# Where GpSimd's sums, the block loads and the statistics of x stand in a two-layer graph kernel

### What is the reference?

```python
def _layernorm(x, axis=-1, eps=1e-5):
    m = jnp.mean(x, axis=axis, keepdims=True)
    v = jnp.var(x, axis=axis, keepdims=True)
    return (x - m) / jnp.sqrt(v + eps)
# layer 0
h = jnp.maximum(_layernorm(x), 0.0)
query = h @ Wq.T + bq; keyt = h @ Wk.T + bk; value = h @ Wv.T + bv
weight = adj * jnp.exp(query @ keyt.T)            # per graph, 256 x 256
weight = weight / jnp.sum(weight, axis=2, keepdims=True)
x = x + weight @ value
# layer 1
h = jnp.maximum(_layernorm(x), 0.0)
A_hat = adj + eye
d = A_hat.sum(axis=-1) ** (-0.5)
x = x + (A_hat * d[:, :, None] * d[:, None, :]) @ (h @ W + b)
```

### Which lines change?

- GpSimd adds the identity to the two diagonal 128 x 128 blocks of `adjt` in place, ScalarE copies it to `hat_hi`, and GpSimd takes the difference for `hat_lo`; `hat` and `eye` are gone.
- GpSimd's four sums of hT of the next graph come ahead of its work on `rs_x` and `xb`; the differences `ht_sum_lo` move to the next step, behind `hat_lo`. ScalarE's copies `ht_sum_hi` stand between the two exponentials.
- The blocks of h are loaded ahead of `x_in` and `xb`, and VectorE's transposes of them come ahead of the value sums.
- The mean and variance of x come from two passes on ScalarE (a copy and a square, each with a sum over the row) and three small operations of VectorE, in place of `bn_stats` and `bn_aggr`.
- `x1b` is computed in two halves, behind the first and the second `h1_lo`; `bn_stats` of `x1` follows each half of it; the copy `d` is a multiplication by one.

```diff
@@ -98,8 +97,8 @@
-        st_x, st_1 = sb("st_x", [P, NT, 6]), sb("st_1", [P, NT, 6])
-        mv_x, mv_1 = sb("mv_x", [P, NT, 2]), sb("mv_1", [P, NT, 2])
+        x_sum, neg_mean, x_square = sb("x_sum", [P, NT]), sb("neg_mean", [P, NT]), sb("x_square", [P, NT])
+        st_1, mv_1 = sb("st_1", [P, NT, 6]), sb("mv_1", [P, NT, 2])
         ve_x, ve_1 = sb("ve_x", [P, NT]), sb("ve_1", [P, NT])
@@ -228,6 +227,11 @@
                     sp.dma_start(h_dram.rearrange("(t p) d -> p t d", p=P), h[:]).then_inc(h_stored, 16)
+                if prev and ahead:
+                    sp.wait_ge(h_stored, (this - 1) * 16)
+                    if older:
+                        sp.wait_ge(ht_ready[1], this)
+                    load_h_blocks(sp)
                 if second:
@@ -239,11 +243,6 @@
                     sp.dma_start(xb[:], x_this.rearrange("(t p d) -> p t d", p=P, d=D)).then_inc(xb_loaded, 16)
-                if prev and ahead:
-                    sp.wait_ge(h_stored, (this - 1) * 16)
-                    if older:
-                        sp.wait_ge(ht_ready[1], this)
-                    load_h_blocks(sp)
                 if main:
@@ -270,15 +269,12 @@
             pool.memset(ident[:], 0.0)
-            pool.memset(eye[:], 0.0).then_inc(ident_zero, 1)
+            pool.memset(minus_half[:], -0.5).then_inc(ident_zero, 1)
             pool.wait_ge(ident_zero, 1)
...
                                base=0, pattern=[[-1, P]], channel_multiplier=1).then_inc(ident_ready, 1)
-            pool.affine_select(out=eye[:], in_=eye[:], compare_op=ALU.not_equal, fill=1.0, base=0,
-                               pattern=[[P, NT], [-1, N]], channel_multiplier=1)
-            pool.memset(minus_half[:], -0.5).then_inc(ident_ready, 1)
             pool.wait_ge(consts_ready, 1)
-            pool.wait_ge(ident_ready, 2)
+            pool.wait_ge(ident_ready, 1)
@@ -304,16 +300,19 @@
                     pool.wait_ge(adjt_ready, this - 1)
-                    pool.wait_ge(p_lo_ready[1], this - 1)
+                    pool.wait_ge(p_ready[1], this - 1)
                     if main:
                         pool.wait_ge(ht_lo_ready[1], this)
+                    for t in range(NT):
+                        diagonal = adjt[:, t, t * P:(t + 1) * P]
+                        last = pool.tensor_tensor(diagonal, diagonal, ident[:], ALU.add)
+                    last.then_inc(hat_ready, 1)
+                    pool.wait_ge(hat_hi_ready, this - 1)
                     if older:
                         pool.wait_ge(z_done[1], this - 2)
-                    pool.tensor_tensor(hat_hi[:], adjt[:], eye[:], ALU.add).then_inc(hat_hi_ready, 1)
-                    pool.tensor_tensor(hat[:], adjt[:], eye[:], ALU.add).then_inc(hat_ready, 1)
-                    pool.wait_ge(hat_ready, this - 1)
-                    pool.tensor_tensor(hat_lo[:], hat[:], hat_hi[:].bitcast(fp32), ALU.subtract).then_inc(hat_lo_ready, 1)
-
+                    pool.tensor_tensor(hat_lo[:], adjt[:], hat_hi[:].bitcast(fp32), ALU.subtract).then_inc(hat_lo_ready, 1)
+                    if main:
+                        ht_sums_low(this)
                     pool.wait_ge(ve_1_done, this - 1)
@@ -326,24 +325,27 @@
-                    if not prev:
-                        pool.wait_ge(bias_rows_loaded, 32)
-                    pool.wait_ge(xb_loaded, this * 16)
-                    for t in range(NT):
-                        last = pool.tensor_tensor(xb[:, t, :], xb[:, t, :], bv_row[:], ALU.add)
-                    last.then_inc(xb_ready, 1)
                 if ahead and not main:
...
                     ht_sums_low(this + 1)
+                if main and ahead and prev:
+                    pool.wait_ge(v_done[V3], this)
+                    ht_sums(this + 1)
                 if second:
...
                     pool.tensor_tensor(rs_x[:], ve_x[:], minus_half[:], ALU.pow).then_inc(rs_x_done, 1)
-                if main and ahead:
+                if main:
+                    if not prev:
+                        pool.wait_ge(bias_rows_loaded, 32)
+                    pool.wait_ge(xb_loaded, this * 16)
+                    for t in range(NT):
+                        last = pool.tensor_tensor(xb[:, t, :], xb[:, t, :], bv_row[:], ALU.add)
+                    last.then_inc(xb_ready, 1)
+                if main and ahead and not prev:
                     pool.wait_ge(v_done[V3], this)
                     ht_sums(this + 1)
-                    ht_sums_low(this + 1)
@@ -416,9 +418,31 @@
+            def x_sums(graph):
+                act.wait_ge(x_loaded, graph * 16)
+                for t in range(NT):
+                    last = act.activation(unused_x[:, t, :], x_in[:, t, :], ACT.Copy, accum_out=x_sum[:, t:t + 1])
+                last.then_inc(x_sum_ready, 1)
...
+            def x_squares(graph):
...
+                act.wait_ge(neg_mean_ready, graph)
+                for t in range(NT):
+                    last = act.activation(unused_x[:, t, :], x_in[:, t, :], ACT.Square, bias=neg_mean[:, t:t + 1],
+                                          accum_out=x_square[:, t:t + 1])
+                last.then_inc(x_square_ready, 1)
...
+            def hat_high(this):
+                act.wait_ge(hat_ready, this)
+                act.activation(hat_hi[:], adjt[:], ACT.Copy).then_inc(hat_hi_ready, 1)
...
                     layer_norm_x(this, prev, older)
+                if prev:
+                    if older:
+                        act.wait_ge(z_done[1], this - 2)
+                    hat_high(this - 1)
                 if main:
@@ -435,11 +459,17 @@
                     keep_p5(this)
+                    if second:
+                        x_sums(this + 2)
                     act.wait_ge(v_done[V2], this)
                     act.activation(v_hi[:, 0, 0, 0:HD], ps[:, VA, 0:HD], ACT.Copy).then_inc(v_hi_ready[0], 1)
+                    if second:
+                        x_squares(this + 2)
                     act.wait_ge(v12_ready, this)
...
                 if ahead and not main:
+                    x_sums(this + 1)
+                    x_squares(this + 1)
                     layer_norm_x(this, prev, older)
@@ -460,6 +492,8 @@
                     for t in range(NT):
+                        if ahead and prev and t:
+                            ht_sums_high(this + 1)
                         act.wait_ge(s_done[t], this)
@@ -478,7 +512,8 @@
                                        ACT.Copy).then_inc(ht_hi_ready[j], 1)
-                    ht_sums_high(this + 1)
+                    if not prev:
+                        ht_sums_high(this + 1)
                 if ahead:
@@ -608,25 +643,18 @@
-            def statistics(graph, first=None, second=None):
-
-                dve.wait_ge(x_loaded, graph * 16)
-                for t in range(NT):
-                    last = dve.bn_stats(st_x[:, t, :], x_in[:, t, :])
-                last.then_inc(bn_x_done, 1)
-                dve.wait_ge(bn_x_done, graph)
-                if first:
-                    first()
-                for t in range(NT):
-                    last = dve.bn_aggr(mv_x[:, t, :], st_x[:, t, :])
-                last.then_inc(mv_x_done, 1)
-                dve.wait_ge(mv_x_done, graph)
-                dve.tensor_scalar(ve_x[:], mv_x[:, :, 1], EPS, None, ALU.add).then_inc(ve_x_done, 1)
-                if second:
-                    second()
+            def x_mean(graph):
+                dve.wait_ge(x_sum_ready, graph)
+                dve.tensor_scalar(neg_mean[:], x_sum[:], -1.0 / D, None, ALU.mult).then_inc(neg_mean_ready, 1)
...
+            def x_variance(graph):
+                dve.wait_ge(x_square_ready, graph)
+                dve.tensor_scalar(ve_x[:], x_square[:], 1.0 / D, EPS, ALU.mult, ALU.add).then_inc(ve_x_done, 1)
...
+            def x_shift(graph):
                 dve.wait_ge(rs_x_done, graph)
-                dve.scalar_tensor_tensor(nb_x[:], mv_x[:, :, 0], -1.0, rs_x[:], ALU.mult,
-                                         ALU.mult).then_inc(ln_x_ready, 1)
+                dve.wait_ge(neg_mean_ready, graph)
+                dve.tensor_tensor(nb_x[:], neg_mean[:], rs_x[:], ALU.mult).then_inc(ln_x_ready, 1)
@@ -653,6 +681,10 @@
+            def add_bias(t, this):
+                dve.scalar_tensor_tensor(x1b[:, t, :], b_row[:], sd[:, t:t + 1], x1[:, t, :],
+                                         ALU.mult, ALU.add).then_inc(x1b_ready[t], 1)
@@ -678,7 +709,7 @@
                     dve.wait_ge(bn_1_done, this - 1)
-                    dve.tensor_copy(d[:], dn[:]).then_inc(d_ready, 1)
+                    dve.tensor_scalar(d[:], dn[:], 1.0, None, ALU.mult).then_inc(d_ready, 1)
                     for t in range(NT):
@@ -700,15 +731,24 @@
                                           ALU.subtract).then_inc(h1_lo_ready[t], 1)
+                        if t == 0:
+                            add_bias(0, this - 1)
                 if main and not prev:
...
                     value_u2(this)
```

(58 more changed lines are left out.)

### What does the profiler show before the change?

One profiled execution on the slowest core, in us unless ns is written; L12 is line 12 of the kernel. 1 busy time (PEld: TensorE's weight loads), 2 busy tenths in 40 slices (PEclk: granted clock), 3 DMA queues, 4 the chain that ended last, 5 costly groups with the idle time before them and its releaser, 6 DMA issues.

```text
span 1768.0 us, 37337 instructions
## 1 busy us (share of the span) xinstructions
PE 1661.1 (94%) x12010; PEld 1558.4 (88%) x12010; DVE 1583.7 (90%) x3558; ACT 866.5 (49%) x1875; POOL 985.6 (56%) x970
## 2 busy tenths in 40 slices
PE   8899999999999999999999999999999999999997
PEld 6789899898888888899998888988998988998996
DVE  6889999999989989899999989989999999998995
ACT  3545445454544454454454454445544444554542
POOL 2655555556556556556556555555665655665561
PEclk9999999999999999999999999999999999999998
DMA  5454354354454554544544543544544545545530
GB/s 174 102 118 132 91 148 131 91 143 126 102 139 112 119 137 98 136 134 102 135 133 100 137 133 90 146 120 105 142 123 106 139 110 121 139 114 118 139 97 27
DMA packets 494415, 212.66 MB, mean 120 GB/s; under 512 B 402496, under 2 KB 427072, under 8 KB 494400
## 3 DMA queue, kind: packets, MB, share of 16 engines
q1 hardware_dynamic: 492480, 210.89, 47.2%
q10 hardware_dynamic: 1920, 1.58, 0.3%
HBM read 146.28 MB, written 66.13 MB: 120 GB/s over the span
## 4 chain that ended last, share of the span: by engine, by line
DVE 29%; issue 29%; POOL 24%; ACT 14%; PE 3%; POOLq 1%; DMA 1%; ACTq 0%; DVEq 0%; SPq 0%
DVE late L740 7%; POOL hat L313 5%; POOL hat_hi L312 5%; POOL hat_lo L315 5%; POOL ht_sum_lo L300 4%; DVE ht L638 4%; ACT late L430 4%; ACT h_hi L432 4%; DVE z_lo L734 3%; DVE st_x L615 3%; POOL rs L318 2%; ACT ht_hi L478 2%; ACT ht_sum_hi L401 2%; DVE p L747 2%; POOL xb L333 1%
## 5 line engine op out<-in xcount | busy, mean ns | idle before, releaser
L333 POOL TENSOR_TENSOR xb<-xb,bv_row 128x512 f32<-128x512 f32 x128 | 165.8, 1316 | 292.3 <-DMA xb<-in_x_dram 292.3
L300 POOL TENSOR_TENSOR ht_sum_lo<-ht_sum,ht_sum_hi 128x512 fp32r<-128x512 f32 x128 | 194.2, 1537 | 207.6 <-ACT ht_sum_hi L401 207.5
L797 PE MATMUL ps<-ht_hi,m_hi 128*128 128x256 f32 x1024 | 286.2, 279 | 0.6 <-DVE m_lo L523 0.6
L799 PE MATMUL ps<-ht_lo,m_hi 128*128 128x256 f32 x1024 | 285.8, 279 | 0.0
L800 PE MATMUL ps<-ht_hi,m_lo 128*128 128x256 f32 x1024 | 285.6, 279 | 0.0
L797 PE MATMUL ps<-w_hi,z_hi 128*128 128x512 f32 x512 | 209.0, 408 | 50.9 <-DVE z_lo L734 50.8
L406 ACT ACTIVATE g_hi<-ps,u_col 128x256 fp32r<-128x256 f32 x256 | 106.2, 466 | 203.9 <-PE ps L800 203.9
L800 PE MATMUL ps<-w_hi,z_lo 128*128 128x512 f32 x512 | 204.6, 400 | 0.0
L799 PE MATMUL ps<-w_lo,z_hi 128*128 128x512 f32 x512 | 204.3, 399 | 0.0
L797 PEld LDWEIGHTS ps<-ht_hi,m_hi 128*128 128x128 f32 x1024 | 192.5, 188 | 0.7 <-DVE m_lo L523 0.7
L800 PEld LDWEIGHTS ps<-ht_hi,m_lo 128*128 128x128 f32 x1024 | 192.4, 188 | 0.0
(11 more groups left out here) (146 smaller groups left out, 5773.4 us busy)
## 6 DMA issues: line engine op xcount, KB each, us to landing
x_in<-in_x_dram SPq DMA_DIRECT2D x64, 512.0 KB, 6.7
xb<-in_x_dram SPq DMA_DIRECT2D x64, 512.0 KB, 7.4
out_dram<-late SPq DMA_DIRECT2D x128, 256.0 KB, 2.1
h_scratch<-h SPq DMA_DIRECT2D x62, 512.0 KB, 3.8
h_blocks<-h_scratch SPq DMA_DIRECT2D x248, 128.0 KB, 4.8
adj_in<-in_adj_dram SPq DMA_DIRECT2D x64, 256.0 KB, 2.9
adj_blocks<-in_adj_dram SPq DMA_DIRECT2D x256, 64.0 KB, 2.5
dn_row<-dn_scratch SPq DMA_DIRECT2D x64, 128.0 KB, 2.9
```

The lines of the kernel that those rows point to most:

```text
L300: pool.tensor_tensor(ht_sum_lo[:, pair], ht_sum[:, pair], ht_sum_hi[:, pair].bitcast(fp32), ALU.subtract).then_inc(ht_sum_lo_ready, 1)
L333: last = pool.tensor_tensor(xb[:, t, :], xb[:, t, :], bv_row[:], ALU.add)
L797: pe.matmul(dst, a_hi[:, c, cols], b_hi[:, c, :], start=(first and c == 0), stop=False, skip_group_check=not first)
L799: pe.matmul(dst, a_hi[:, c, cols], b_lo[:, c, :], start=False, stop=False, skip_group_check=not first)
```

### What were the times without the change?

| | before |
|---|---|
| median of 3 runs | 1765.69 us (1755.89 to 1776.26) |
| profiled execution: its time / its span | 1769.79 us / 1768.0 us |
| mean granted TensorE clock | 0.991 of full speed |
| busy, share of the span: TensorE matmul | 1661.1 us, 94% |
| VectorE | 1583.7 us, 90% |
| ScalarE | 866.5 us, 49% |
| GpSimd | 985.6 us, 56% |
| chain that ended last, by engine | DVE 29%, issue 29%, POOL 24%, ACT 14%, PE 3% |
| issue to landing, median: x_in, xb, h store, h_blocks | 6.7, 7.4, 3.8, 4.8 us |

### Faster or slower?

Faster: a run takes 3.2% less time than it did.

The kernel after takes 1708.95 us (median of 4 runs, 1705.20 to 1711.91), beside 1763.25 us for the kernel before in 4 runs (1755.89 to 1776.26). The ratio is 0.9683 with a 95% interval of 0.962 to 0.9747: 3.2% faster.

A forecast was written before the change was run, and what follows sets the result against it. TensorE was taken as the bound, with a floor of 1,677 us. From 1,766 us, 31 and 0.1 x 64 us came off, giving about 1,730; a little added for the transposes' waits on blocks made 1,735 us, range 1,690 to 1,795.

The forecast's parts named there:

- The frame: TensorE sets the 27.0 us a graph; its matmuls idle only 50.9 us of 1,000, in two waits.
- the cause it named for half of the gain: GpSimd trades two of three 1.3 us passes for two quarter-size additions, so rs_1, h1 and v_p1 come earlier: 31 us.
- its two waits: TensorE waits for z_lo before the products with W, 0.88 us a graph, and for v_p1 in the values, 0.49 us.
- The limit of 88 us: What TensorE's waits for z_lo and v_p1 are worth together over 64 graphs.
- the floor: 1,677 us, the least time with TensorE's waits for z_lo and v_p1 gone, unless matmuls get shorter.
- the wait for v_p1: TensorE's wait in the values, 0.49 us a graph, was expected to vanish: 0.49 x 64 = 31 us.
- the ring: Loop of dependences through VectorE, ScalarE and GpSimd, ended by TensorE's waits for z_lo and v_p1; the change shortens it.
- the first wait: TensorE's wait for z_lo before the products with W, 0.88 us a graph; expected to stay near 0.8 us.
- a new owner: ScalarE's four passes over x, 0.8 us each, ahead of z_hi, need x_in, now loaded after h's store and block issues.
- the term for its fall: 0.1 us a graph over 64 graphs, taken off for TensorE's wait for z_lo.
- the likeliest case: y and h come 2 us earlier, the four block issues take about 3 us, x_in lands near the values' end.
- the slow one: Issues stay 6 us, x_in lands 2 us later, z_lo's wait grows 1.5 us a graph: about 1,830 us; slower, 0.22.

### Why was the prediction right, and where its reasons failed?

The prediction was 1,735 us with a range of 1,690 to 1,795 us, faster by over 1% as the likeliest; the kernel took 1,709 us, 3.2% less than before. The frame held; the cause it named for half of the gain did not. Its 31 us for that half came out although the reason given for them was wrong, so the closeness of the number is in part luck.

**The main cause.** The move of x1b (x1 plus the scaled bias, on VectorE) from behind z_lo into VectorE's waits for h1. Alone in the kernel before it gave 2.4% (1,714.2 us beside 1,758.5 us); undone alone in the kernel after, it cost the whole gain (1,780.2 us beside 1,774.2 us for the kernel before). In the kernel before, x1b took 2 x 1,118 ns on VectorE's way to p, p_lo, ht_lo, y and h, work that the next step waits for; behind h1_lo it takes 2 x 744 ns, and VectorE had idled for 0.86 us a graph there. The prediction named this move in half a sentence, among what leaves the stretch ahead of p, and gave it no price.

**Held in the main: TensorE sets the step, and only its two waits can be won.** They went from 1.38 to 0.57 us a graph, which is 0.81 x 64 = 52 us beside the measured 54 us. But a step got shorter by 1.2 us in the profiled executions (26.8 to 25.6 us), so a third of it came off TensorE's busy time, which the prediction took as fixed. The limit of 88 us stood: the fastest variant, with x_in loaded ahead of the blocks again, took 1,693.9 us, and the floor was 1,677 us.

**Held: the wait for v_p1 vanishes, 31 us.** The trace of the kernel after does not list it.

**Failed: "GpSimd trades two of its three passes of 1.3 us for two quarter-size additions, so rs_1 and with it h1 and v_p1 come earlier".** With the three full passes put back alone, the kernel took 1,713.5 us, 0.9669 of before beside 0.9683 for the kernel after, and the wait stayed away. With x1b alone moved in the kernel before, and all passes of GpSimd as they were, the wait vanished too. That v_p1 waits behind GpSimd in program order did not say what had to get shorter; the ring was shortened on VectorE, where x1b left the stretch ahead of p.

**Real, but worth nothing measurable: "VectorE loses two passes over x, 1.3 us a graph".** With the statistics back on VectorE alone the kernel took 1,708.7 us, 0.9634 of before. The passes were real (VectorE's busy time in 1,000 us is 934 with them and 887 without), but without them VectorE waited 0.86 us a graph for ScalarE's sums.

**Held in kind, mis-sized: the first wait gets a new owner, x_in, and stays near 0.8 us.** It did get this owner: the load of x_in and the store of h have 27% of the chain that ended last, and with x_in loaded ahead of the blocks again the kernel took 1,693.9 us, 0.9547 of before. But the wait is 0.57 us: the term for its fall was 0.1 us a graph and measured 0.31 us, which is 0.21 x 64 = 13 us of the 26 us by which the forecast was too high. Of the rest, 6 us had been added to the sum for VectorE's waits for the blocks; these measured 0.20 us a graph, and TensorE shows no wait for h behind them. Another 3 us is the kernel before itself, 1,763 us in 4 runs beside the 1,766 us of 3 that the sum started from. The four issues took 2.9 us, as the likeliest case had it, and not the 6 us of the slow one, and x_in took 4.3 us to land instead of the 6.7 us of before.

**Not seen at all: VectorE and GpSimd slow each other.** This made VectorE's ht_lo 1.8 times as long (1,235 ns against 685) and x1b 1.5 times (1,118 against 744) in the kernel before, and the prediction had no term for it. With GpSimd's sums of hT put back behind rs_x and xb, alone, the kernel took 1,944.5 us, 1.0976 of before; the stretched p, s_sum, p_lo and ht_lo account for 3.65 us a graph, 234 us. In that run rs_x, and with it xb and the sums, waited 11.56 us for the variance of x. It seems that the sums needed a new place because the statistics came late; what the old place costs with early statistics, or with xb ahead of rs_x as before, was not tried on the kernel after.

**What the parts are worth together.** One move gives (x1b), two give nothing measurable when each is undone alone (identity, statistics), one costs 1.4% (x_in behind the blocks), and without one the kernel is 13% slower (the sums). These do not add up to 3.2%: 2.4 less 1.4 is 1.0. The moves depend on each other. With x1b moved alone, the sums of hT ran beside p and took it from 412 to 958 ns; in the kernel after p has 412 ns again. The earlier transposes of h and the halves of bn_stats were never put back alone, so their share stays open.

### What carries over to other kernels?

Where two engines slow each other, a group's mean length is not a property of the operation: look for the same shape at two lengths (685 and 1,235 ns here) before moving work, and ask of each move which operations it will run beside afterwards. Two moves that each gave time here, x1b behind h1_lo (2.4%) and GpSimd's ht_sum_lo away from ht_lo (0.8%), lost 0.9% together: in some steps GpSimd's addition to xb then fell beside x1b, which took 1,008 ns on average against 756 with x1b moved alone. That this is the whole loss was not shown. And an engine behind which a wait stands in program order is not yet the one to relieve: try the move alone from the side of the old kernel, and its undoing from the side of the new one.

### What did the runs show of the hardware?

- A VectorE operation on two float32 tensors in SBUF took up to 2.3 times its time beside a GpSimd tensor_tensor: 412 to 684 and 958 ns for p, 419 to 951 ns for p_lo, 474 to 955 ns for s_sum (all 128x256), 685 to 1,235 ns for ht_lo and 744 to 1,582 ns for x1b (128x512). GpSimd's addition to xb took 1,316 ns before and 1,512 ns after.
- z_lo, whose other input lies in PSUM, took 659 to 686 ns on average in every kernel, also right beside GpSimd's addition to xb. The Trainium skill, page "SBUF — State Buffer", section "Who interferes with whom", says that a VectorE instruction with two SBUF inputs contends with a GpSimd instruction that reads SBUF, and one with at most one SBUF input outside the 2-port modes does not; these lengths agree.
- A tiny operation can pay for a whole large one: nb_x, 128x2, took 153 ns on average before and 1,250 ns beside GpSimd's 128x512 addition to xb after. With the sums put back it ended at 912.80 us in one step, and GpSimd's two additions at 912.78 us. The same section calls the shared port pair "an exclusive lock"; the trace agrees.
- Four block loads of 128 KB took 2.9 us to issue and 3.6 us to land with neither x_in nor xb in front of them, 3.0 and 3.7 us with x_in alone in front, and 6.0 us (one of them held up for 3.9 us) and 4.8 us with both.
